# Banded cross-attention and a binarized feed-forward on eight cores: a table filled earlier, a product reordered, and residual and weight sums in cheaper forms

## The chip, the cores and the metric

The kernel runs on all 8 NeuronCores of one Trainium2 chip, in one launch and without any exchange between the cores. The metric is the device time of the slowest core in microseconds (us). A core has five engines that run side by side and meet only at semaphores: TensorE (PE, matmuls and turns), VectorE (DVE), ScalarE (ACT), GpSimd (POOL) and SyncE (SP, which here issues the DMAs).

## The reference, cut to what matters

```python
x = x + xattn(layernorm(x), ctx, ctx, Wq, bq, Wk, bk, Wv, bv, Wo, bo)   # x, ctx: (4, 512, 256)
x = x + ffn(layernorm(x), w1, b1, w2, b2)

# xattn: 16 heads of 16; query i sees the keys j with |i - j| <= 64
scores = q @ k.T / 4;  attn = softmax(scores, masked outside the band)
out = (attn @ v) @ Wo.T + bo

# ffn: hidden 1024; weights binarized, one scale per row
bw = mean(abs(w), axis=1) * sign(w)
out = gelu(x @ bw1.T + b1) @ bw2.T + b2          # exact gelu
```

Everything is float32.

## The kernel before, in words

**Tiling.** Each core takes half a sequence: 256 queries (two tiles of 128) and 320 keys (its half and the band's reach). Everything between the first and the second residual stays on the chip. The 16 heads are handled as four units of four heads; the two halves m = 0, 1 of the 256 features hold two units each. Matmuls in float32 run as two passes each (the page counts each pass as one instruction), those in f32r as one; a float32 value that has to keep its precision in f32r is split into a high and a low part (`n2_hi`, `n2_lo`, `hid_hi`, `hid_lo`) and multiplied twice.

**Order.** There is no scheduler: each engine's list is written out by hand, and semaphores (one for each kind of event, such as `k_ready` or `attn_ready`) tie them. SP issues at the start x, `first` (context and half of Wk), `second` (half of Wq, tables, biases, half of Wv), `rest` (the other halves), bo, w1, w2 and wo, in this order on one queue.

**Head.** PE first runs `keep_busy` (L538 to L540), three products of ones with 512 columns that nobody reads, and then the keys' product (`project`, L545, matmuls at L543) from `first`. DVE and POOL meanwhile compute the layer norm of x: statistics at L401, the power -1/2 on POOL (L237 to L244), `norm1` at L412. PE turns norm1 (L642), ACT and DVE copy it to `norm1_t` (L356, L471), PE forms q. ACT adds the keys' bias (`k_t`, L351). To compute four heads in one product, `k_t` is spread into the block diagonal `k_diag`: three blocks on DVE (L418), one on POOL (L247). After its block POOL clears half of the table `v_ones` (L295), sets its ones (L301) and adds bo to x (`x_bo`, L306). `scores(0)` (L550) waits for both parts of `k_diag` and for q.

**Middle.** A unit's scores lie in three banks. DVE finds their maxima (L431, L441, L443), PE subtracts them with a product (`shift`, L573), ACT takes the exponentials (L340). `v_t` is turned by DVE (L425) and spread into `v_ones` (L196) by POOL and DVE. `context(u)` (L584) multiplies probabilities with `v_ones`, whose columns of ones give the sums for the softmax. The half m = 1 of the value product stands in two parts around `scores(1)` (L662 and L665).

**Output.** DVE divides the context by its sums (`divide`, L448), PE turns it (L614 to L619), ACT adds the value bias (L371, L375: `attn`). In the banks `proj_bank` PE adds up x + bo (a product with `ident`, L680), and attn times wo (`attention_out`, L621, float32). DVE takes the statistics of this x1 directly from the bank.

**Sums of w1.** The scale of each row of w1 is its mean absolute value: DVE clears the signs (`abs1`, L488), POOL adds the two halves (`size1`, L321), and PE adds over partitions by products with ones (`total_size`, L627 to L632). Each product has 256 columns and is written at bank column n, so that each one overwrites what the one before left to the right of column n, and only column n is read in the end. These eight products stand behind `attention_out`. Then come the turns of norm2 (L705) and x1 (L698), `hidden` (L719) and `ffn_out` (L734).

## Time and profile before

| | us |
|---|---|
| median of 3 runs (lowest, highest) | 52.4 (52.34, 52.77) |
| the profiled execution | 52.35 |
| its span on the slowest core (core 0) | 50.6 |
| spans of the eight cores | 48.9 to 50.6 |
| PE busy, share of the span | 44.3, 88% |
| DVE, ACT, POOL busy | 29.9, 22.3, 22.8 |

The span runs from a core's first instruction of the program to its last; the rest of the device time lies around it. Busy shares are means over stages that have different limits, so the chain of waits and the timeline tell more than they do. Durations of matmuls include a drain that overlaps the next one; the distance between two starts is what a matmul costs in a row of them.

### The profile page before, as it was taken

The numbers are of one execution on the slowest core, as the hardware profiler recorded it, in microseconds if no ns is written. First come the engines' busy times: TensorE is split into PE (matmuls) and PEld (weight loads), VectorE is DVE, ScalarE is ACT, GpSimd is POOL, SyncE is SP. The second block draws the span as 40 slices with busy tenths as digits, with TensorE's granted clock in tenths as the row PEclk, the third lists the DMA queues.
The fourth block names the chain that finished last, engine by engine and source line by source line (L and its number), as shares of the span: only waits on it lengthen the run. The fifth ranks groups of instructions, "written<-read, shape, count | busy, mean of one in ns | idle before, by whom it ended". The sixth has DMA issues, their size and how long they took to land.

```text
span 50.6 us, 1092 instructions; the slowest of 8 cores (48.9 to 50.6 us)
## 1 busy us (share of the span) xinstructions
PE 44.3 (88%) x422; PEld 34.3 (68%) x422; DVE 29.9 (59%) x76; ACT 22.3 (44%) x42; POOL 22.8 (45%) x49
## 2 busy tenths in 40 slices
PE   1999998668999999978999999979999899999700
PEld 1525055628977859926878777848888899999500
DVE  2819601990799995799982305206770649997510
ACT  3800004230004889943669960057104999960000
POOL 5822704989300999897069900000995001450000
PEclk9999999999999999999999999999999999999999
DMA  0399997999998100000000000000000000000032
GB/s 0 79 275 108 249 309 199 180 318 291 317 395 316 66 0 13 0 0 0 0 0 19 0 0 0 0 0 13 0 6 0 0 0 0 0 0 0 0 129 79
DMA packets 1445, 4.25 MB, mean 84 GB/s; under 512 B 160, under 2 KB 544, under 8 KB 1184
## 3 DMA queue, kind: packets, MB, share of 16 engines
q1 hardware_dynamic: 1440, 4.19, 28.7%
q8 instruction: 3, 0.05, 0.4%
q14 instruction: 2, 0.02, 0.1%
HBM read 3.93 MB, written 0.26 MB: 83 GB/s over the span
## 4 chain that ended last, share of the span: by engine, by line
PE 83%; DVE 5%; issue 3%; ACT 2%; DVEq 0%; ACTq 0%
PE bank L543 13%; PE bank L593 13%; PE bank L540 11%; PE bank L562 9%; PE bank L719 8%; PE bank L629 7%; PE bank L734 7%; PE bank L581 5%; PE bank L622 4%; PE bank L680 2%; DVE part_max L431 2%; DVE y L533 2%; PE bank L569 1%; ACT k_t L351 1%; PE bank L617 1%
## 5 line engine op out<-in xcount | busy, mean ns | idle before, releaser
L431 DVE TRANSPOSE_TENSOR_REDUCE part_max<-bank 128x16 f32<-128x512 f32 (+2 forms) x12 | 6.3, 568 | 2.5 <-PE bank L569 2.5
L593 PE MATMUL bank<-v_ones,probs 128*64 128x68 f32 (+1 forms) x176 | 6.6, 229 | 0.0
L562 PEld LDWEIGHTS bank<-q_t,k_diag 64*128 64x128 f32 x80 | 5.5, 187 | 1.5 <-ACT q_t L351 1.1
L540 PE MATMUL bank<-ones 128*128 128x512 f32 x6 | 5.5, 1088 | 1.1 <-DVE ones L462 1.1
L340 ACT ACTIVATE probs<-bank 128x512 f32<-128x512 f32 (+2 forms) x12 | 5.1, 500 | 2.8 <-PE bank L581 2.8
L593 PEld LDWEIGHTS bank<-v_ones,probs 128*64 128x64 f32 (+1 forms) x176 | 5.4, 127 | 1.3 <-issue 0.6
L562 PE MATMUL bank<-q_t,k_diag 64*128 64x160 f32 (+4 forms) x80 | 5.7, 279 | 0.6 <-ACT q_t L351 0.6
L351 ACT ACTIVATE k_t<-bank,second 128x320 f32<-128x320 f32 x2 | 1.1, 528 | 11.0 <-PE bank L543 11.0
L196 POOL COPY v_ones<-v_t 32x320 f32<-32x320 f32 x6 | 3.6, 607 | 2.1 <-DVE v_t L425 1.9
L247 POOL TENSOR_SCALAR k_diag<-k_t,second 128x320 f32<-128x320 f32 x5 | 2.6, 533 | 4.0 <-ACT k_t L351 4.0
L388 ACT ACTIVATE hid<-bank,second,alpha 128x256 f32<-128x256 f32 x8 | 4.1, 568 | 0.5 <-PE bank L719 0.4
L345 ACT ACTIVATE sign<-w 128x1024 fp32r<-128x1024 f32 x4 | 4.2, 1062 | 0.0
L629 PE MATMUL bank<-ones,size 128*128 128x256 f32 (+1 forms) x20 | 4.1, 349 | 0.0
L540 PEld LDWEIGHTS bank<-ones 128*128 128x128 f32 x6 | 1.8, 328 | 3.2 <-issue 2.1
L241 POOL TENSOR_TENSOR rstd<-mv,eps 128x1 f32<-128x1 f32 x2 | 0.4, 189 | 7.9 <-DVE mv L403 7.9
L734 PE MATMUL bank<-hid_lo,sign 128*128 128x256 f32 x16 | 3.9, 280 | 0.0
L734 PE MATMUL bank<-hid_hi,sign 128*128 128x256 f32 x16 | 3.9, 281 | 0.0
L191 POOL TENSOR_TENSOR hid_lo<-hid,hid_hi 128x256 fp32r<-128x256 f32 x2 | 1.5, 736 | 5.3 <-DVE hid_hi L522 5.3
L629 PEld LDWEIGHTS bank<-ones,size 128*128 128x128 f32 x20 | 3.6, 190 | 0.4
L581 PE MATMUL bank<-max_diag,quad_ones 128*128 128x512 f32 (+1 forms) x12 | 3.3, 387 | 0.5 <-DVE max_diag L443 0.5
L191 DVE TENSOR_TENSOR hid_lo<-hid,hid_hi 128x256 fp32r<-128x256 f32 x6 | 3.4, 570 | 0.2
L719 PE MATMUL bank<-n_hi,sign 128*128 128x256 f32 x16 | 3.2, 292 | 0.1
(89 smaller groups left out, 87.3 us busy)
## 6 DMA issues: line engine op xcount, KB each, us to landing
w<-w_t SPq DMA_DIRECT2D x2, 1024.0 KB, 12.3
first<-ctx_wk SPq DMA_DIRECT2D x1, 448.0 KB, 5.4
rest<-w_rest SPq DMA_DIRECT2D x1, 384.0 KB, 6.7
second<-wq_tables SPq DMA_DIRECT2D x1, 314.0 KB, 5.9
x_in<-x SPq DMA_DIRECT2D x1, 256.0 KB, 3.0
wo<-wo_t SPq DMA_DIRECT2D x1, 256.0 KB, 13.2
y_out<-y SPq DMA_DIRECT2D x2, 128.0 KB, 1.8
bo_row<-bo SPq DMA_DIRECT2D x1, 128.0 KB, 9.0
```

Source lines behind the costliest of these rows:

```text
L191: return eng.tensor_tensor(lo, whole, hi.bitcast(F32), ALU.subtract)
L340: act.activation(probs[:, u, 2 * NQ * n + a:2 * NQ * n + b], score_bank(u, n)[:, a:b], ACT.Exp, scale=SCALE).then_inc(probs_ready, 1)
L345: act.activation(dst.rearrange("p a b -> p (a b)")[:, width * half:width * (half + 1)], w.rearrange("p a b -> p (a b)")[:, width * half:wi ...
L431: own.mark(dve.tensor_reduce(top[:, (2 * NQ * n + a) // KB:(2 * NQ * n + b) // KB], score_bank(u, n)[:, a:b].rearrange("p (a b) -> p a b", ...
L540: pe.matmul(bank[spare_bank][:, :], ones[:, :], part(ones[:, :], [0, 4], [1, P]), start=True, stop=True)
L543: return pe.matmul(to, w[:, c, :], src[:, c, :], start=(c == 0), stop=(c == C - 1))
L562: pe.matmul(score_bank(u, n)[:, at + KB * i0:at + KB * i1], k_diag[rows, m, j, :], q_t[rows, m, KB * i0:KB * i1], start=(k == 0), stop=Fal ...
L581: pe.matmul(to, quad_ones[:, :], top, start=False, stop=True, skip_group_check=True).then_inc(shifted, 1)
L593: return pe.matmul(to[q0 % P:q0 % P + width, at + ROW * side:at + ROW * (side + 1)], probs[:, u, slot + q0:slot + q0 + width], v_ones[:, u ...
L629: ins = pe.matmul(bank[b][:, n:n + width], size[:, P * n:P * (n + 1)], part(ones[:, :], [0, -(-width // P)], [1, min(width, P)]), start=Tr ...
L719: ins = pe.matmul(bank[hidden_bank[n % RING]][:, 0:NQ], sign1[:, c, P * n:P * (n + 1)], (n2_hi, n2_lo)[h][:, c, :], start=(h == 0 and c == 0),
L734: ins = pe.matmul(bank[ffn_bank[c]][:, 0:NQ], sign2[:, n, P * c:P * (c + 1)], (hid_hi, hid_lo)[h][:, n, :], start=(n == 0 and h == 0), sto ...
```

## The change

It has five parts.

1. POOL's clearing of its half of `v_ones` stands among its first instructions, behind `ident` and ahead of `key16` and `quad_ones`; before, it stood behind POOL's first key block.
2. PE turns norm1 ahead of the keys' product, and the third warm-up product has 256 columns instead of 512. ACT copies `norm1_t` ahead of `k_t`. The half of Wv that was a part of `second` is a load of its own, `wv0`, behind `second` in SP's queue.
3. x + bo is split by DVE into f32r parts `x_hi` and `x_lo`, and added to the bank by two f32r products with `ident_r`, a rounded copy of `ident`.
4. The half m = 1 of the value product stands as a whole behind `scores(1)`; DVE forms q of that half ahead of turning v. `abs1` moves on DVE from ahead of the second scores' maxima to behind the split of x + bo. On PE the residual, `attention_out` and the turns of the second half are interleaved by tile, so that a tile of attention is turned once it is divided.
5. The sums of w1 have 128 columns instead of 256.

PE's rows where the kernel starts; `first` is the load with context and Wk, `norm` is norm1, `second` holds Wq and (before) Wv. Before:

```order
L540 MATMUL bank<-ones 128x512 x3
L543 MATMUL bank<-first 128x320 x2
L642 MATMUL bank<-ident,norm 128x128 x4
L543 MATMUL bank<-norm_t,second 128x256 x2
L543 MATMUL bank<-first,second 128x320
```

The same place now:

```order
L548 MATMUL bank<-ones 128x512 x2
L548 MATMUL bank<-ones 128x256
L654 MATMUL bank<-ident,norm 128x128 x4
L552 MATMUL bank<-first 128x320 x2
L552 MATMUL bank<-norm_t,second 128x256 x2
L552 MATMUL bank<-first,wv 128x320
```

The four turns have moved ahead of the keys' product, the last warm-up product is half as wide, and the value product reads `wv0`.

PE's rows from the residual to the first turn of norm2; `size` is size1, `norm` is norm2. Before:

```order
L680 MATMUL bank<-x_bo,ident 128x256 x2
L622 MATMUL bank<-wo,attn 128x256 x2
L617 MATMUL bank<-ident,attn_q 128x128 x2
L622 MATMUL bank<-wo,attn 128x256 x2
L629 MATMUL bank<-ones,size 128x256 x8
L705 MATMUL bank<-ident,norm 128x128 x2
```

And now:

```order
L632 MATMUL bank<-x_hi,ident_r 128x256
L632 MATMUL bank<-x_lo,ident_r 128x256
L636 MATMUL bank<-wo,attn 128x256
L626 MATMUL bank<-ident,attn_q 128x128
L632 MATMUL bank<-x_hi,ident_r 128x256
L632 MATMUL bank<-x_lo,ident_r 128x256
L626 MATMUL bank<-ident,attn_q 128x128
L636 MATMUL bank<-wo,attn 128x256 x3
L643 MATMUL bank<-ones,size 128x128 x8
L719 MATMUL bank<-ident,norm 128x128 x2
```

The residual of each tile is two f32r products, the first tile's turn stands ahead of the second tile's residual, and each sum is half as wide.

DVE's rows from its value copies to the second layer norm's statistics; `inv` and `attn_q` are of the divide. Before:

```order
L196 COPY v_ones<-v_t 32x20x16 x2
L452 RECIPROCAL inv<-bank 128x16
L456 TENSOR_TENSOR attn_q<-bank,inv 128x128 x2
L452 RECIPROCAL inv<-bank 128x8
L456 TENSOR_TENSOR attn_q<-bank,inv 128x128
```

And now:

```order
L196 COPY v_ones<-v_t 32x20x16 x2
L453 RECIPROCAL inv<-bank 128x16
L457 TENSOR_TENSOR attn_q<-bank,inv 128x128 x2
L503 CAST x_hi<-x_bo 128x512
L505 TENSOR_TENSOR x_lo<-x_bo,x_hi 128x512
L508 TENSOR_SCALAR abs<-w 128x2048
L453 RECIPROCAL inv<-bank 128x8
L457 TENSOR_TENSOR attn_q<-bank,inv 128x128
```

Three instructions now stand between the divide of the first half and those of the second.

The diff, cut to its core (declarations of new tiles and semaphores and the host's packing of `wv_t` are left out):

```diff
@@ -36,7 +36,7 @@
 RING = 4
 LO_ON_POOL = (2, 5)
 LAST = 3
-WARM = 3
+WARM = (512, 512, 256)
 
 
 PLACE = {0: 0, 1: 1, 3: 2, 2: 3, 4: 4}
...
@@ -220,6 +220,7 @@
             sp.dma_start(x_in[:, :, :], x).then_inc(x_loaded, 16)
             sp.dma_start(first[:, :, :], ctx_wk).then_inc(first_loaded, 16)
             sp.dma_start(second[:, :], wq_tables).then_inc(second_loaded, 16)
+            sp.dma_start(wv0[:, :, :], wv_t).then_inc(wv0_loaded, 16)
             sp.dma_start(rest[:, :, :, :], w_rest).then_inc(rest_loaded, 16)
             sp.dma_start(bo_row[:, :], bo.partition_broadcast(P)).then_inc(bo_loaded, 16)
             sp.dma_start(w1[:, :, :], w1_t).then_inc(w1_loaded, 16)
@@ -264,6 +265,8 @@
             pool.wait_ge(ones_ready, 1)
             pool.affine_select(ident[:, :], ones[:, :], [[-1, P]], ALU.is_equal, 0.0, base=0,
                                channel_multiplier=1).then_inc(ident_ready, 1)
+            pool.memset(v_ones[:, 2:UNITS, :, :], 0.0).then_inc(v_zeroed_pool, 1)
+            pool.wait_ge(v_zeroed_pool, 1)
             pool.wait_ge(ident_ready, 1)
             pool.wait_ge(quads_cleared, 1)
             pool.wait_ge(keys_cleared, 1)
@@ -292,9 +295,7 @@
 
             pool.wait_ge(k_ready, 1)
             key_block(0, HU - 1).then_inc(k_diag_pool, 1)
-            pool.memset(v_ones[:, 2:UNITS, :, :], 0.0).then_inc(v_zeroed_pool, 1)
             pool.wait_ge(k_diag_pool, 1)
-            pool.wait_ge(v_zeroed_pool, 1)
             pool.wait_ge(v_zeroed, 1)
             for p in range(HU):
                 r = slice(KB * p, KB * (p + 1))
@@ -350,10 +351,10 @@
                 act.wait_ge(made, n)
                 act.activation(dst, src, ACT.Identity, bias=bias).then_inc(ready, 1)
 
+            act.wait_ge(norm1_turned, 1)
+            act.activation(norm1_t[:, 0, :], bank[norm1_bank[0]][:, 0:NQ], ACT.Identity).then_inc(norm1_t_act, 1)
             act.wait_ge(second_loaded, 16)
             add_bias(k_t[:, 0, :], bank[k_bank][:, 0:NK], bk[:, 0:1], k_made, 1, k_ready)
-            act.wait_ge(norm1_turned, 1)
-            act.activation(norm1_t[:, 0, :], bank[norm1_bank[0]][:, 0:NQ], ACT.Identity).then_inc(norm1_t_act, 1)
             add_bias(q_t[:, 0, :], bank[q_bank[0]][:, 0:NQ], bq[:, 0:1], q_made, 1, q0_ready)
             add_bias(k_t[:, 1, :], bank[k_bank][:, 0:NK], bk[:, 1:2], k_made, 2, k_ready)
             exponentials(0)
@@ -462,6 +463,8 @@
             dve.memset(ones[:, :], 1.0).then_inc(ones_ready, 1)
             dve.memset(edge16[:, :], 0.0).then_inc(edges_zeroed, 1)
             dve.memset(v_ones[:, 0:2, :, :], 0.0).then_inc(v_zeroed, 1)
+            dve.wait_ge(ident_ready, 1)
+            dve.tensor_copy(ident_r[:, :], ident[:, :]).then_inc(ident_r_ready, 1)
             dve.wait_ge(x_loaded, 16)
             for t in range(TT):
                 statistics(x_in[:, t, :], stats1, mv1, rstd1, stats1_ready, t)
@@ -480,13 +483,10 @@
             bank_max(1, 1)
             bank_max(1, 2)
             unit_max(1)
-            turn_values(0)
             dve.wait_ge(q_made, 2)
             dve.tensor_scalar(q_t[:, 1, :], bank[q_bank[1]][:, 0:NQ], bq[:, 1:2], None,
                               ALU.add).then_inc(q1_ready, 1)
-            dve.wait_ge(w1_loaded, 16)
-            dve.tensor_scalar(abs1[:, :, :].bitcast(U32), w1[:, :, :].bitcast(U32), 0x7FFFFFFF, None,
-                              ALU.bitwise_and).then_inc(abs1_ready, 1)
+            turn_values(0)
             for u in (2, 3):
                 for n in range(BANKS):
                     bank_max(u, n)
@@ -499,6 +499,14 @@
             i.then_inc(v_ready_dve, 1)
             dve.wait_ge(context_made, 2)
             divide(0, 0, TT)
+            dve.wait_ge(x_bo_ready, 1)
+            own.mark(dve.tensor_copy(x_hi[:, :, :], x_bo[:, :, :]))
+            own.wait()
+            dve.tensor_tensor(x_lo[:, :, :], x_bo[:, :, :], x_hi[:, :, :].bitcast(F32),
+                              ALU.subtract).then_inc(x_split, 1)
+            dve.wait_ge(w1_loaded, 16)
+            dve.tensor_scalar(abs1[:, :, :].bitcast(U32), w1[:, :, :].bitcast(U32), 0x7FFFFFFF, None,
+                              ALU.bitwise_and).then_inc(abs1_ready, 1)
             for t in range(TT):
                 dve.wait_ge(context_made, 4 + t)
                 divide(1, t, 1)
@@ -535,9 +543,10 @@
 
         @block.tensor
         def _(pe):
-            def keep_busy(n):
-                for _ in range(n):
-                    pe.matmul(bank[spare_bank][:, :], ones[:, :], part(ones[:, :], [0, 4], [1, P]), start=True, stop=True)
+            def keep_busy(widths):
+                for n in widths:
+                    pe.matmul(bank[spare_bank][:, 0:n], ones[:, :], part(ones[:, :], [0, n // P], [1, P]),
+                              start=True, stop=True)
 
             def product(to, w, src, c):
                 return pe.matmul(to, w[:, c, :], src[:, c, :], start=(c == 0), stop=(c == C - 1))
@@ -618,6 +627,11 @@
                 if m == 1 or t == TT - 1:
                     ins.then_inc(attn_turned, 1)
 
+            def residual(t):
+                for n, half in enumerate((x_hi, x_lo)):
+                    pe.matmul(bank[proj_bank[t]][:, 0:D], ident_r[:, :], half[:, t, :], start=(n == 0), stop=False,
+                              skip_group_check=True)
+
             def attention_out(t, m):
                 ins = pe.matmul(bank[proj_bank[t]][:, 0:D], attn[:, m, P * t:P * (t + 1)], wo[:, m, :],
                                 start=False, stop=(m == C - 1), skip_group_check=True)
@@ -626,15 +640,13 @@
 
             def total_size(size, b, n, made, last, width):
 
-                ins = pe.matmul(bank[b][:, n:n + width], size[:, P * n:P * (n + 1)],
-                                part(ones[:, :], [0, -(-width // P)], [1, min(width, P)]), start=True, stop=True)
+                ins = pe.matmul(bank[b][:, n:n + width], size[:, P * n:P * (n + 1)], ones[:, 0:width],
+                                start=True, stop=True)
                 if n == last:
                     ins.then_inc(made, 1)
 
             pe.wait_ge(ones_ready, 1)
             keep_busy(WARM)
-            pe.wait_ge(first_loaded, 16)
-            project(bank[k_bank][:, 0:NK], wk0, ctx_in, k_made)
             pe.wait_ge(ident_ready, 1)
             for t in range(TT):
                 pe.wait_ge(norm1_ready, t + 1)
@@ -643,10 +655,13 @@
                                        norm1[:, t, P * c:P * (c + 1)], ident[:, :])
                     if t == TT - 1:
                         ins.then_inc(norm1_turned, 1)
+            pe.wait_ge(first_loaded, 16)
+            project(bank[k_bank][:, 0:NK], wk0, ctx_in, k_made)
             pe.wait_ge(second_loaded, 16)
             pe.wait_ge(norm1_t_act, 1)
             pe.wait_ge(norm1_t_dve, 1)
             project(bank[q_bank[0]][:, 0:NQ], wq0, norm1_t, q_made)
+            pe.wait_ge(wv0_loaded, 16)
             product(bank[v_bank][:, 0:NK], wv[0], ctx_in, 0)
             pe.wait_ge(q0_ready, 1)
             scores(0)
@@ -658,11 +673,10 @@
             pe.wait_ge(k_ready, 2)
             project(bank[q_bank[1]][:, 0:NQ], wq1, norm1_t, q_made)
             shift(1)
-            pe.wait_ge(v_turned, 1)
-            product(bank[v_bank][:, 0:NK], wv[1], ctx_in, 0)
             pe.wait_ge(q1_ready, 1)
             scores(1)
-            product(bank[v_bank][:, 0:NK], wv[1], ctx_in, 1).then_inc(v_made, 1)
+            pe.wait_ge(v_turned, 1)
+            project(bank[v_bank][:, 0:NK], wv[1], ctx_in, v_made)
             shift(2)
             pe.wait_ge(v_ready, 1)
             pe.wait_ge(sums_ready, 1)
@@ -675,22 +689,22 @@
             turn_attention(0, 0)
             turn_attention(0, 1)
             context(3)
-            pe.wait_ge(x_bo_ready, 1)
-            for t in range(TT):
-                pe.matmul(bank[proj_bank[t]][:, 0:D], ident[:, :], x_bo[:, t, :], start=True, stop=False,
-                          skip_group_check=True)
+            pe.wait_ge(x_split, 1)
+            pe.wait_ge(ident_r_ready, 1)
             pe.wait_ge(wo_loaded, 16)
             pe.wait_ge(attn_ready, 1)
-            for t in range(TT):
-                attention_out(t, 0)
-            for t in range(TT):
-                turn_attention(1, t)
+            residual(0)
+            attention_out(0, 0)
+            turn_attention(1, 0)
+            residual(1)
+            turn_attention(1, 1)
+            attention_out(1, 0)
             for t in range(TT):
                 pe.wait_ge(attn_ready, 2 + t)
                 attention_out(t, 1)
             pe.wait_ge(size1_ready, 1)
             for n in range(FC):
-                total_size(size1, alpha1_bank, n, alpha1_made, FC - 1, NQ)
+                total_size(size1, alpha1_bank, n, alpha1_made, FC - 1, P)
 
             def turn_x1(t):
                 pe.wait_ge((x1_act, x1_dve)[t], 1)
```

## Rows read from the trace of the kernel before

**Rows 1.** The page, part 4: the chain that ended last, shares of the span by engine.

```profile
PE 83%; DVE 5%; issue 3%; ACT 2%; DVEq 0%; ACTq 0%
```

**Rows 2.** Timeline of core 0, all engines, 5.5 to 11.6 us; columns: start, us, engine, line, operation.

```profile
5.50 0.93 DVE L412 TENSOR_SCALAR norm<-x_in,mv,rstd 128x256 f32<-128x256 f32 x2 [0.33 <-POOL rstd L243]
...
6.64 1.61 PE L543 MATMUL bank<-first 128*128 128x320 f32 x4
...
8.35 0.53 ACT L351 ACTIVATE k_t<-bank,second 128x320 f32<-128x320 f32 x1 [6.06 <-PE bank L543]
...
8.98 0.54 POOL L247 TENSOR_SCALAR k_diag<-k_t,second 128x320 f32<-128x320 f32 x1 [0.66 <-ACT k_t L351]
...
9.07 2.39 DVE L418 TENSOR_SCALAR k_diag<-k_t,second 128x320 f32<-128x320 f32 x3
...
9.29 1.10 PE L543 MATMUL bank<-norm_t,second 128*128 128x256 f32 x4 [0.61 <-ACT norm_t L356]
...
9.46 1.23 POOL L295 MEMSET v_ones<- 128x1360 f32 x1
...
10.43 0.47 ACT L351 ACTIVATE q_t<-bank,second 128x256 f32<-128x256 f32 x1 [1.28 <-PE bank L543]
...
11.56 1.21 PE L562 MATMUL bank<-q_t,k_diag 64*128 64x128 f32 x16 [0.62 <-ACT q_t L351]
```

**Rows 3.** Line L418 on core 0: count, shortest, median and longest in ns.

```profile
L418 DVE TENSOR_SCALAR k_diag<-k_t,second x3: 369/373/1803, 9.1 to 11.1; 128x320 f32<-128x320 f32 x3
```

**Rows 4.** Line L540 on core 0, then on core 1: shortest, median, longest in ns.

```profile
L540 PE MATMUL bank<-ones x6: 1061/1061/1221, 1.1 to 5.5; 128*128 128x512 f32 x6
...
L540 PE MATMUL bank<-ones x6: 592/958/1223, 1.1 to 5.0; 128*128 128x512 f32 x6
```

**Rows 5.** Timeline of core 0, POOL, 2 to 5 us.

```profile
2.33 0.58 POOL L277 MEMSET quad_ones<- 32x32 f32 x4
...
4.63 0.19 POOL L241 TENSOR_TENSOR rstd<-mv,eps 128x1 f32<-128x1 f32 x1 [1.73 <-DVE mv L403]
```

**Rows 6.** Timeline of core 0, 16 to 24 us.

```profile
16.45 2.05 POOL L247 TENSOR_SCALAR k_diag<-k_t,second 128x320 f32<-128x320 f32 x4 [3.33 <-ACT k_t L351]
...
18.80 1.21 PE L562 MATMUL bank<-q_t,k_diag 64*128 64x128 f32 x16
...
23.01 0.82 PE L581 MATMUL bank<-max_diag,quad_ones 128*128 128x512 f32 x3 [0.53 <-DVE max_diag L443]
```

**Rows 7.** Timeline of core 0, 31 to 40 us.

```profile
31.32 1.13 PE L680 MATMUL bank<-x_bo,ident 128*128 128x256 f32 x4
...
33.89 1.13 PE L622 MATMUL bank<-wo,attn 128*128 128x256 f32 x4 [0.35 <-ACT attn L375]
...
34.85 3.62 PE L629 MATMUL bank<-ones,size 128*128 128x256 f32 x16
...
36.28 0.99 DVE L412 TENSOR_SCALAR norm<-bank,mv,rstd 128x256 f32<-128x256 f32 x2 [0.29 <-POOL rstd L243]
...
38.31 0.38 PE L705 MATMUL bank<-ident,norm 128*128 128x128 f32 x2
...
39.48 0.72 PE L719 MATMUL bank<-n_hi,sign 128*128 128x256 f32 x4
```

**Rows 8.** Timeline of core 0 (first five rows), line L629 (last row).

```profile
18.20 1.38 DVE L488 TENSOR_SCALAR abs<-w 128x2048 uint32<-128x2048 uint32 x1
...
26.80 2.36 POOL L321 TENSOR_TENSOR size<-abs 128x1024 f32<-128x1024 f32 x1
...
27.87 0.49 DVE L456 TENSOR_TENSOR attn_q<-bank,inv 128x128 f32<-128x128 f32 x2
...
30.57 0.21 DVE L452 RECIPROCAL inv<-bank 128x8 f32<-128x8 f32 x1 [2.21 <-PE bank L593]
...
41.34 0.53 PEld L629 LDWEIGHTS bank<-ones,size 128*128 128x128 f32 x4
...
L629 PEld LDWEIGHTS bank<-ones,size x20: 187/190/192, 34.6 to 41.7; 128*128 128x128 f32 x20
```

More of the change, by code:

```diff
@@ L98, in xattn_ffn_kernel @@
         second = sb("second", [P, C_END])
-        rest = sb("rest", [P, 3, C, P])
+        wv0, rest = sb("wv0", [P, C, P]), sb("rest", [P, 3, C, P])
         wo = sb("wo", [P, C, D])
@@ L124, in xattn_ffn_kernel @@
         x_in, x_bo = sb("x_in", [P, TT, D]), sb("x_bo", [P, TT, D])
+        x_hi, x_lo = sb("x_hi", [P, TT, D], F32R), sb("x_lo", [P, TT, D], F32R)
         stats1, mv1, rstd1 = sb("stats1", [P, TT, 6]), sb("mv1", [P, TT, 2]), sb("rstd1", [P, TT])
```

20 lines of the change are left out of this document (10 added, 10 removed).

## The prediction

> **What bounds the kernel now.** The page first: on the slowest core, with its span of 50.6 us, TensorE (PE) holds 83% of the chain that ended last [rows 1]. So a gain must shorten PE's own work on that chain or close one of its gaps. The profiled execution took 52.35 us, 1.75 us more than its span, beside a median of 52.4 us; I count against 52.35 and let the 1.75 us stand. Then the timeline of core 0, engine by engine, at the four places that the change touches.
>
> Head. PE's first real product starts at 6.64 and k_t is ready at 8.35 + 0.53 = 8.88; q_t is ready at 10.90, but the scores start only at 11.56 [rows 2]. The row blames q_t. VectorE's (DVE's) three key blocks end later, at 9.07 + 2.39 = 11.46, and 0.1 us after that PE starts: these blocks end the wait. They need not take 2.39 us. Two of the three took 0.37 us and one 1.80 us [rows 3], and that one spans the POOL key block (8.98 to 9.52) and the POOL memset of v_ones (9.46 to 10.69) [rows 2]: POOL kept DVE out for both.
>
> Second scores. POOL's four key blocks end at 18.50, PE starts at 18.80 behind half of the value product, and 0.53 us are lost later, at 23.01, waiting for DVE's maximum [rows 6].
>
> Output. From 31.32 PE goes through the residual (four passes), attention_out, two turns, a wait of 0.35 us for ScalarE's (ACT's) copy, attention_out again, then 3.6 us of sums of w1 [rows 7]. The statistics of x1 end inside these sums: the second norm2 is ready at 36.28 + 0.99 = 37.27 and the first near 36.8, while PE first turns norm2 at 38.31 [rows 7]. The sums are on the chain, 1.5 us longer than what they cover.
>
> Clock. PEclk says nine tenths or more throughout, but the durations tell what it says nothing of: on core 0 a warm-up pass of 512 columns takes 1061 ns, and six starts from 1.1 to 5.5 us stand 0.85 us apart; on core 1 the shortest takes 592 ns [rows 4]. 0.85 us for 1024 cycles is the lower level, 1.2 GHz; core 1 reached 2.4 GHz about halfway through its six passes, core 0 after all six. Before its clock rose each had kept PE busy without a break from 1.1 us.
>
> **Head, step by step.** The last warm-up product is halved: its two passes take 0.43 instead of 0.85, so PE is free at 1.11 + 0.16 + 4 x 0.85 + 2 x 0.43 = 5.54 instead of 6.40 (0.16 is the slower first start, 1221 against 1061 ns [rows 4]). norm1 comes in two pieces at about 5.9 and 6.43 [rows 2]. Four turns go ahead of the keys' product; they stand 0.11 us apart at the upper level (one lasts 0.27, two together 0.38 [rows 7]), twice that at the lower. The last two start at 6.50 and PE is free at 6.72 (upper) or 6.94 (lower). The product started at 6.64, when `first` landed, so it starts 0.1 to 0.3 later; but norm1_t is copied while it runs, and the q product (1.10 us) follows at once instead of 9.29.
>
> POOL's memset (1.23) moves ahead of its tables, which ended at 2.33 + 0.58 = 2.91 and now end near 4.2; its first rstd starts at 4.63 [rows 5]: covered, with 0.4 us to spare. DVE's new ident_r (at most 0.37, the time of a key block with 320 columns [rows 3]) runs before the statistics that this rstd waits for. wv0 becomes a load of its own: one more issue in SP's queue, ahead of rest, bo, w1, w2 and wo. The bytes in front of each of these are the same as before, so I cost it at nothing; the cover is the transfers already queued, and if it were gone `rest` would be late by one issue, before PE wants it.
>
> Upper level all the way: k product 6.72 to 7.8 (four passes of 0.27), or, as core 0 was slow until about 7.2 (its four passes took 1.61 [rows 2]), 6.94 to 8.15; k_t ready 8.9 as before; POOL's key block holds DVE 0.53 and three blocks follow at 0.29 start to start: 8.9 + 1.35 = 10.25. q_t is ready by 9.8. Scores at 10.35 instead of 11.56: -1.2. The ends for the DVE wait: 1.1 (three times 0.37) and 2.4 (as now); 1.35 is nearest to the rows.
>
> Lower level until q is through: k product 6.94 + 4 x 0.53 = 9.07, ended 9.25; k_t 9.85; key blocks 11.2; q product 9.07 + 4 x 0.43 = 10.8, q_t 11.4; scores at 11.45: -0.1.
>
> Which? After the change PE idles from 5.54 to 5.9 and near 6.4, and works four short turns in between. Cores that had risen by 5.5 are not touched. Core 0, and every core that like it comes late, now has a broken stretch where it had an unbroken one. The kernel's time is that of the slowest of eight, so one late core is enough. I take -0.1.
> The Trainium skill (TensorE: Matmul & The Clock Gate, Part 1) says that the throttled state is the default and activity releases it, and that the moment varies from run to run. The two cores of rows 4 agree with the second half. By the rule a broken warm-up risks a later rise, which makes the sum 49.7; with the clock of the rows kept it would be 48.6.
>
> **Second scores.** Half the value product (0.54 us) moves behind the scores, where PE waits 0.53 us for DVE anyway. Scores can start at 18.56 instead of 18.80, the second side at 18.68 when ACT's exponentials are in: -0.15. DVE turns v after q_t instead of before: POOL's value copies start 0.2 later, but abs1 no longer runs beside them, and context, which wants them, comes only after the third maximum: nothing. If that cover were gone it would cost the 0.2.
>
> **Output.** DVE gets three operations after the first divide, which ends at 27.87 + 0.49 = 28.36: x_hi, x_lo and abs1 (1.38) [rows 8]. The trace shows neither of the first two at this width; normalizing both tiles, as many columns, took 0.99 in two instructions [rows 7], so at most 1.0 each as a bound above, and 0.35 each below, a quarter of abs1's columns at abs1's rate. I take 0.45 for the copy and 0.75 for the difference of two inputs. The three end at 31.0 (30.4 to 31.8); PE needs x_split at 31.32, ready by 30.4 at worst. The divide of 30.57 slips to 31.0 [rows 8], its attn_q to 31.5 (32.3 at worst, 0.2 too late for the turn below). PE: residual 0 at 31.33 (two f32r passes, about 0.34 with the first one's start), attention_out 0.43, turn at 32.10 (attn_q is there), residual 1 0.23, turn at 32.44, attention_out 0.43 to 32.98. ACT's copy of the first turn follows 0.3 us of drain and itself takes less than q_t's 0.47 with twice the columns [rows 2]: done by 32.9, so the wait of 0.35 is gone. attention_out 1 starts at 32.98 instead of 33.89, less a shorter first pass: statistics 1.0 earlier. -1.0.
>
> **Sums.** size1 now waits for abs1 (31.0) plus POOL's 2.36 [rows 8]: 33.4, and 34.2 at worst; PE comes at 33.84. Just covered; behind it in POOL's queue the rstd of x1 is wanted at 34.3. Sixteen passes at 0.216 become 128 columns. The same line with 1 column loads weights 0.113 apart (four in 0.53, one in 0.19: 0.34/3 [rows 8]), and 128 columns take 0.107: so 16 x 0.113 = 1.8 instead of 3.45. End 35.65. But norm2's first piece, 1.0 earlier, is ready at 35.82 and its second at 36.27: the norm ends the wait now. Turns at 35.87, and as the first hidden product came 1.17 after the first turn [rows 7], hidden at 37.05 instead of 39.48: 2.4 for output and sums together, of which the sums give 1.4, not 1.65. From there to the end (8.3 us) PE runs as before.
>
> Sum: 52.35 - 0.1 - 0.15 - 1.0 - 1.4 = 49.7.
>
> **Rivals.**
> B, the clock rises as before (on all cores by 7.2 us). For it: the turns follow each other closely and the idle is under 0.5 us. Against: core 0 had not risen after 4.5 us of full work. The key blocks' gain counts: 49.7 - 1.1 = 48.6. If DVE's blocks stay stuck, now behind POOL's four small memsets, the change doesn't do there what it says: blocks of 2.4 instead of 1.35 make B 49.65.
> The Trainium skill (SBUF — State Buffer, Who interferes with whom) has the port pair of DVE and POOL as an exclusive lock, where the second "fully blocks"; the 1.80 us row agrees. By it only what POOL really runs then can hold DVE, and of the four small memsets two fit between three blocks: B would come out between 48.6 and 49.65.
> C, weight loads bound the sums: one lasts 0.19 us [rows 8], and if 128 columns don't cover it, 16 x 0.19 = 3.0; end 36.9, 1.0 after norm2: 50.7. For it: each sum has weights of its own. Against: 1-column passes stood 0.11 apart. A size1 that comes 1 us late (POOL held by DVE) gives the same time.
> D, slower: the clock stays low until the second scores at 18.8. PE is on the chain nearly without a gap from 11.5 on, so each us at the lower level loses half: (18.8 - 11.5)/2 = 3.65, 49.7 + 3.65 = 53.3. It decides from a rise later than about 16.8. Against: from 6.94 on PE is busy without a break again.
>
> **How the numbers follow.** Forecast 0.50, B 0.30, C 0.16, D 0.04. The range goes from B less 0.3 (key blocks at their lower end, 1.1) to C plus 0.2 (the worst abs1): 48.3 to 50.9; outside lie D and the tails. Changes under 1% (0.5 us), about what a measurement of this kernel can tell from none, need D half way or two losses at once: faster 0.94, same 0.03, slower 0.03.
>
> **What would show it.** Right: key blocks of DVE under 1.5 us together; residual passes 0.12 apart; no ACT wait before attention_out 1; sums near 1.8 us, followed by a short wait for norm2; 0.2 to 0.5 us of gap before the second scores; on at least one core passes of the keys' product 0.53 us apart and scores not before 11.3. Wrong: all cores with 0.27 us apart (B), sums near 3 us or a wait for size1 (C), scores at the lower level (D), or a wait of PE for attn_q behind abs1.

## The result, and the profile after

| | before | after |
|---|---|---|
| median of 4 runs (lowest, highest), us | 52.48 (52.34, 52.77) | 48.75 (48.57, 48.81) |
| ratio, 95% interval | | 0.928 (0.923 to 0.932) |
| the profiled execution, us | 52.35 | 48.81 |
| its span, slowest core, us | 50.6 (core 0) | 47.1 (core 2) |

The kernel became 3.7 us, 7.2%, faster. The forecast was 49.7; the time is that of rival B, 48.6. Where later runs of a kernel contained executions in which a core or two stood some 1.5 us behind the others, its median takes in all of them, and its ratio only the others.

The spans of the cores after, the two ends of the eight:

```profile
core 2: 47.1 us, clock 0.996
...
core 7: 46.5 us, clock 0.997
```

The chain that ended last, after, shares of the span by engine (before: [rows 1]):

```profile
PE 69%; DVE 9%; DMA 7%; POOL 3%; issue 3%; ACT 1%; DVEq 0%; POOLq 0%; ACTq 0%
```

The chain now begins with the load of x, which is the 7% of DMA, where it began with the warm-up products before. DVE's and POOL's shares are the two layer norms, DVE's key blocks and the last additions to y.

Timeline of core 2 after, all engines, the head (columns: start, us, engine, line, operation, and in brackets the engine's idle time before it and what ended it; to be laid beside [rows 2]):

```profile
1.12 4.63 PE L548 MATMUL bank<-ones 128*128 128x512 f32 x6 [1.12 <-DVE ones L463]
...
4.34 0.43 DVE L402 BATCH_NORM_STATS2 stats<-x_in 128x6 f32<-128x256 f32 x1 [1.47 <-DMA x_in<-x]
...
6.03 0.94 DVE L413 TENSOR_SCALAR norm<-x_in,mv,rstd 128x256 f32<-128x256 f32 x2 [0.34 <-POOL rstd L244]
...
6.59 0.87 PE L654 MATMUL bank<-ident,norm 128*128 128x128 f32 x4 [0.83 <-DVE norm L413]
...
7.30 1.24 PE L552 MATMUL bank<-first 128*128 128x320 f32 x4
...
8.38 1.03 PE L552 MATMUL bank<-norm_t,second 128*128 128x256 f32 x4
8.64 0.53 ACT L352 ACTIVATE k_t<-bank,second 128x320 f32<-128x320 f32 x1 [0.87 <-PE bank L552]
...
9.27 0.72 POOL L248 TENSOR_SCALAR k_diag<-k_t,second 128x320 f32<-128x320 f32 x1 [1.75 <-ACT k_t L352]
9.28 1.18 DVE L419 TENSOR_SCALAR k_diag<-k_t,second 128x320 f32<-128x320 f32 x3 [1.36 <-ACT k_t L352]
9.44 0.47 ACT L352 ACTIVATE q_t<-bank,second 128x256 f32<-128x256 f32 x1 [0.27 <-PE bank L552]
...
10.56 1.21 PE L571 MATMUL bank<-q_t,k_diag 64*128 64x128 f32 x16 [0.62 <-DVE k_diag L419]
```

Line L419 on core 2 (shortest, median, longest in ns; before: [rows 3]):

```profile
L419 DVE TENSOR_SCALAR k_diag<-k_t,second x3: 368/389/584, 9.3 to 10.1; 128x320 f32<-128x320 f32 x3
```

Three things show here. The four passes of the keys' product take 1.24 us, not 1.61: the clock was at its upper level (2.4 GHz) by then, on this core and on the other seven. The key blocks end 1.29 us after k_t (9.17 to 10.46); before it was 2.58. And q_t is ready at 9.91, so these blocks still end the wait for the scores, at 10.56. The head is 1.0 us shorter although x landed so late on this core that its statistics start at 4.34 and its norm at 6.03. On core 0 before, they started at 3.81 and 5.50:

```profile
3.81 0.43 DVE L401 BATCH_NORM_STATS2 stats<-x_in 128x6 f32<-128x256 f32 x1 [1.05 <-DMA x_in<-x]
```

The output and the sums of w1, timeline of core 2 after (before: [rows 7]):

```profile
27.06 0.42 DVE L503 CAST x_hi<-x_bo 128x512 fp32r<-128x512 f32 x1
27.51 0.69 DVE L505 TENSOR_TENSOR x_lo<-x_bo,x_hi 128x512 fp32r<-128x512 f32 x1
...
28.11 1.22 DVE L508 TENSOR_SCALAR abs<-w 128x2048 uint32<-128x2048 uint32 x1
...
29.48 2.36 POOL L322 TENSOR_TENSOR size<-abs 128x1024 f32<-128x1024 f32 x1 [3.98 <-DVE abs L508]
...
30.11 0.39 PE L632 MATMUL bank<-x_hi,ident_r 128*128 128x256 f32 x1
...
31.18 0.72 ACT L376 ACTIVATE attn<-bank,second 128x128 f32<-128x128 f32 x2 [2.25 <-PE bank L626]
...
31.34 1.46 PE L636 MATMUL bank<-wo,attn 128*128 128x256 f32 x6
...
32.63 1.95 PE L643 MATMUL bank<-ones,size 128*128 128x128 f32 x16
...
34.06 1.00 DVE L413 TENSOR_SCALAR norm<-bank,mv,rstd 128x256 f32<-128x256 f32 x2 [0.29 <-POOL rstd L244]
...
34.66 0.44 PE L719 MATMUL bank<-ident,norm 128*128 128x128 f32 x2
...
35.90 0.71 PE L733 MATMUL bank<-n_hi,sign 128*128 128x256 f32 x4
```

PE runs from the residual into the sums without a wait, and the sums take 2.0 us instead of 3.6. The account goes from landmark to landmark of PE, in each kernel on its own slowest core:

| stretch | before | after | difference | forecast |
|---|---|---|---|---|
| start to first scores | 11.56 | 10.56 | -1.00 | -0.1 (B: -1.2) |
| to second scores | 7.24 | 7.05 | -0.19 | -0.15 |
| to residual | 12.52 | 12.50 | -0.02 | 0 |
| residual to sums | 3.53 | 2.52 | -1.01 | -1.0 |
| sums to first hidden product | 4.63 | 3.27 | -1.36 | -1.4 |
| to the end of the execution | 12.87 | 12.91 | +0.04 | 0 |

(The last row runs to 52.35 and 48.81; 35.90 + 12.91 = 48.81.) One term is missed, the head's, by 0.9 us, and forecast and result are 0.95 apart.

### The profile page after: what moved, and what is told of

Same layout as the page of the kernel before. It is cut to its first block, busy times and chain, and to the rows that moved or that the text cites. A ratio compares the mean times of both kernels' runs of the same rounds, so it can differ in the third digit from the quotient of the medians.

```text
span 47.1 us, 1098 instructions; the slowest of 8 cores (46.5 to 47.1 us)
## 1 busy us (share of the span) xinstructions
PE 41.2 (87%) x422; PEld 32.7 (69%) x422; DVE 29.8 (63%) x79; ACT 22.6 (48%) x42; POOL 22.2 (47%) x49
## 4 chain that ended last, share of the span: by engine, by line
PE 69%; DVE 9%; DMA 7%; POOL 3%; issue 3%; ACT 1%; DVEq 0%; POOLq 0%; ACTq 0%
PE bank L602 14%; PE bank L571 11%; PE bank L552 11%; PE bank L733 9%; DMA x_in<-x 7%; PE bank L748 7%; PE bank L590 5%; PE bank L636 3%; DVE k_diag L419 3%; POOL rstd L244 2%; DVE norm L413 2%; DVE stats L402 2%; DVE y L541 2%; PE bank L654 2%; PE bank L578 2%
## 5 line engine op out<-in xcount | busy, mean ns | idle before, releaser
L548 PE MATMUL bank<-ones 128*128 128x512 f32 (+1 forms) x6 | 4.6, 946 | 1.1 <-DVE ones L463 1.1
L322 POOL TENSOR_TENSOR size<-abs 128x1024 f32<-128x1024 f32 x1 | 2.4, 2362 | 4.0 <-DVE abs L508 4.0
L196 POOL COPY v_ones<-v_t 32x320 f32<-32x320 f32 x6 | 2.8, 462 | 2.4 <-DVE v_t L426 2.2
L733 PE MATMUL bank<-n_lo,sign 128*128 128x256 f32 x16 | 3.0, 282 | 0.0
L748 PEld LDWEIGHTS bank<-hid_hi,sign 128*128 128x128 f32 x16 | 3.0, 189 | 0.0
```

Of the source, the lines that this page charges most:

```text
L548: pe.matmul(bank[spare_bank][:, 0:n], ones[:, :], part(ones[:, :], [0, n // P], [1, P]), start=True, stop=True)
L733: ins = pe.matmul(bank[hidden_bank[n % RING]][:, 0:NQ], sign1[:, c, P * n:P * (n + 1)], (n2_hi, n2_lo)[h][:, c, :], start=(h == 0 and c == 0),
L748: ins = pe.matmul(bank[ffn_bank[c]][:, 0:NQ], sign2[:, n, P * c:P * (c + 1)], (hid_hi, hid_lo)[h][:, n, :], start=(n == 0 and h == 0), sto ...
```

## The experiments

Times are medians; a ratio is against the kernel before on the same chip, with its 95% interval. All are edits of the changed kernel except the first. The edits are cut to their core ("..."). Experiments 1 to 4 ran on one chip and 5 to 12 on another, so a difference of 0.2 us between the two groups is within the intervals.

**1. The clearing alone moved, in the kernel before.**

```diff
             pool.affine_select(ident[:, :], ...).then_inc(ident_ready, 1)
+            pool.memset(v_ones[:, 2:UNITS, :, :], 0.0).then_inc(v_zeroed_pool, 1)
+            pool.wait_ge(v_zeroed_pool, 1)
...
             key_block(0, HU - 1).then_inc(k_diag_pool, 1)
-            pool.memset(v_ones[:, 2:UNITS, :, :], 0.0).then_inc(v_zeroed_pool, 1)
...
-            pool.wait_ge(v_zeroed_pool, 1)
```

> The kernel before, with only POOL's clearing of its half of v_ones moved to the start. Theory (POOL's memset kept DVE's key blocks waiting, but q is the next to be late): the three DVE key blocks take 1.2 to 1.4 us instead of 2.4 and none lasts over 0.8 us; the scores start when q_t is there, near 11.0 instead of 11.56 us on the slowest cores; time 51.9 us, half of the head's gain. Rival (the four small memsets that now follow POOL's key block keep DVE waiting as long): blocks still over 2.2 us, 52.4 us.

Measured: 52.1 against 52.5, ratio 0.992 (0.989 to 0.996). Of the twelve executions two stand apart and are not in the ratio: 53.9, with one core at 52.2, and 57.4, with cores 0 and 1 at 55.7 and 55.4 and mean clocks of 0.84. Neither was profiled. Timeline of core 4 of this kernel:

```profile
9.00 1.22 DVE L418 TENSOR_SCALAR k_diag<-k_t,second 128x320 f32<-128x320 f32 x3
...
10.37 0.47 ACT L351 ACTIVATE q_t<-bank,second 128x256 f32<-128x256 f32 x1 [1.28 <-PE bank L543]
...
10.90 0.85 PE L562 MATMUL bank<-q_t,k_diag 64*128 64x128 f32 x10
```

The blocks are done at 10.22, but now the scores wait for q_t (10.84). The edit halves the blocks' time and is worth 0.4 us alone, 0.2 less than expected. More is not to be had while q_t comes this late: on the slowest core (1) the scores start at 11.69, 0.05 after q_t.

**2. The clearing back behind POOL's key block, in the changed kernel.**

```diff
-            pool.memset(v_ones[:, 2:UNITS, :, :], 0.0).then_inc(v_zeroed_pool, 1)
-            pool.wait_ge(v_zeroed_pool, 1)
...
             key_block(0, HU - 1).then_inc(k_diag_pool, 1)
+            pool.memset(v_ones[:, 2:UNITS, :, :], 0.0).then_inc(v_zeroed_pool, 1)
...
+            pool.wait_ge(v_zeroed_pool, 1)
```

> The changed kernel, with only the clearing put back behind POOL's first key block. Theory: one DVE key block lasts about 1.8 us again, the three end 2.4 us after k_t, scores start 1.1 us later, 49.9 us. Rival (the turns ahead of the keys' product are what brought the head forward): within 0.4 us of the changed kernel, below 49.2 us.

Measured: seven executions, three at 49.8 (49.78 to 49.85) and four at 50.9 to 51.6; ratio of the three 0.950 (0.945 to 0.954). Line L419 and POOL's clearing on core 1 of this kernel:

```profile
L419 DVE TENSOR_SCALAR k_diag<-k_t,second x3: 386/579/1426, 8.9 to 9.7; 128x320 f32<-128x320 f32 x3
...
9.53 1.40 POOL L296 MEMSET v_ones<- 128x1360 f32 x1
```

The long block is back (1426 ns beside 368 in the changed kernel), and with it 1.0 to 1.1 us. POOL's clearing reads nothing, and DVE still cannot pass it. Who waits depends on the starts. In the changed kernel POOL's block and DVE's first start together at 9.27 and 9.28; DVE's takes its usual 0.39 and POOL's 0.72 instead of its 0.54 [rows 2], and DVE's second then takes 0.58. On core 4 of experiment 1, where POOL's block started 0.09 us ahead of DVE's first, POOL's took its 0.54 and DVE's first 0.63. The Trainium skill (SBUF — State Buffer, Who interferes with whom) says that of DVE in its two-port modes and GpSimd, the one that issues first has the shared ports for the whole instruction. The rows agree where the starts are 0.09 us apart; where they are 0.01 apart they show that one waits for the other, and not which issued first. What the four long executions are, experiment 5 takes up.

**3. The turns behind the keys' product again, short warm-up kept.** This asks what the order on PE is worth, and whether the short turns behind the warm-up endanger the clock.

```diff
             keep_busy(WARM)
+            pe.wait_ge(first_loaded, 16)
+            project(bank[k_bank][:, 0:NK], wk0, ctx_in, k_made)
             pe.wait_ge(ident_ready, 1)
...
-            pe.wait_ge(first_loaded, 16)
-            project(bank[k_bank][:, 0:NK], wk0, ctx_in, k_made)
```

ACT's copy of `norm1_t` moves behind `k_t` with it.

> The changed kernel, with the turns of norm1 and ACT's copy back behind the keys' product. Theory (with the key blocks freed, q is the next to be late on cores whose context lands late, but cores whose x lands late gain): scores start near 10.8 us on cores with late context and 9.5 us on cores with late x; the slowest core decides, 49.0 us, +0.25. Rival (the order is worth the whole second half of the head's gain): 49.3 us or more. Rival (it is worth nothing): 48.7 us.

Measured: 50.62, with one execution at 48.97, four at 50.4 to 50.8 and one at 52.55. The expectation was missed by 1.6 us. In the four of 50.4 to 50.8, which were not profiled, one or two cores have spans of 48.6 to 49.0. The profiled execution is the 52.55; its core 4 has a mean clock of 0.933 and a span of 50.8 us beside 45.8 to 47.4 on the others. PE on that core:

```profile
1.12 4.19 PE L548 MATMUL bank<-ones 128*128 128x512 f32 x6 [1.12 <-DVE ones L463]
7.56 1.96 PE L552 MATMUL bank<-first 128*128 128x320 f32 x4 [2.24 <-DMA first<-ctx_wk]
...
10.98 2.04 PE L552 MATMUL bank<-norm_t,second 128*128 128x256 f32 x4 [0.61 <-DVE norm_t L474]
...
14.02 1.65 PE L571 MATMUL bank<-q_t,k_diag 64*128 64x128 f32 x16
```

Here the keys' product waits 2.24 us for `first`. The trace's clock record on this core rises to full at 4.73, falls to half at 8.14 and rises again at 14.97: the four q passes of 256 columns take 2.04 instead of 1.03 us, and scores start at 14.02. In the changed kernel the turns, which need x and not `first`, stand in the time in which this PE waited for `first`. That this is what spares it such a core is argued from this one profile; that the order alone does not cost 1.9 us is shown by experiment 6.

**4. The changed kernel with the full warm-up.**

```diff
-WARM = (512, 512, 256)
+WARM = (512, 512, 512)
```

> The changed kernel, with the third warm-up product at 512 columns again. Theory (the clock rises by about 7 us with or without it, and the turns wait for norm1 and not for PE on cores with late x): 48.8 us, no difference that can be measured; on every core the keys' product runs at the upper level. Rival (the break in PE's work had cost a later rise on some core of the timed runs): faster, 48.5 us or less. Rival (the longer warm-up holds up the turns): 49.1 us.

Measured: 48.79 (48.67 to 49.25), ratio 0.931 (0.927 to 0.934), no core behind in six executions. In the profiled execution the clock of the eight cores rises between 4.56 and 7.34 us. The half product saved nothing.

**5. The changed kernel once more.** The edit is none.

> The changed kernel as it is, to see its runs beside the others'. In the run with the memset put back, core 6 had the broken stretch of PE's work that the prediction spoke of, and its clock rose only after the keys' product. Theory (this is chance and meets the changed kernel too): most runs at 48.6 to 48.9 us, some, up to half, near 49.8 us, the sum that the prediction made for a late rise. Rival (it came from the memset's place): all runs within 48.5 to 49.0 us.

Measured: 48.60, 48.60, 48.68, 49.89, 50.05, 50.17, a median of 49.29 beside 52.59 before; ratio of the first three 0.925 (0.918 to 0.931). In the last three, one or two of the eight cores have spans of 48.0 to 48.4 while the other cores have 46.0 to 47.0. They were not profiled; the two executions of the same kind that were are in experiments 2 (core 6) and 8 (core 4). There PE on the late core:

```profile
4.70 1.06 PE L548 MATMUL bank<-ones 128*128 128x256 f32 x2
6.38 1.12 PE L654 MATMUL bank<-ident,norm 128*128 128x128 f32 x4 [0.62 <-DVE norm L413]
7.29 2.34 PE L552 MATMUL bank<-first 128*128 128x320 f32 x4
9.42 1.49 PE L552 MATMUL bank<-norm_t,second 128*128 128x256 f32 x4
...
11.65 1.21 PE L571 MATMUL bank<-q_t,k_diag 64*128 64x128 f32 x16 [0.20 <-DVE k_diag L419]
```

The four passes of the keys' product take 2.34 us, nearly twice the 1.24 of the upper level, and the clock record rises at 10.35. This is the forecast's late rise, on a single core. Of the 23 executions with the short warm-up and the turns ahead (the first four, and experiments 2, 5 and 8) eleven were of the long kind, by 1.0 to 1.8 us; of the 30 with the full warm-up and the turns ahead (4 and 9 to 12) none. With the full warm-up and the turns behind, single executions do stand apart (53.9 and 57.4 in experiment 1, 49.74 in experiment 6, up to 57.05 in the kernel before), so the full warm-up alone is no guarantee.

**6. The turns behind the product, full warm-up.** The edits of 3 and 4 together.

> The turns behind the keys' product, and the third warm-up product at 512 columns. Theory (the order alone is worth 0.2 to 0.5 us on cores with late context, and what made the run with the shorter warm-up worse was a late rise of the clock in PE's idle time before the keys' product): 49.0 to 49.2 us, runs within 0.4 us of each other. Rival (the order itself is what costs): 50.4 to 50.7 us again.

Measured: 49.2 (48.96 to 49.74), ratio 0.938 (0.932 to 0.944): 0.4 over experiment 4, since the scores wait for q_t again (on core 3 it is ready at 10.80). That is the order's own worth once the clearing is early; the intervals of the two ratios, 0.932 to 0.944 and 0.927 to 0.934, overlap a little, so its size is rough. The clearing in turn is worth 0.4 while q_t comes late (experiment 1) and 1.1 once it does not (experiment 2): each edit of the head gains in full only with the other. By this path the head would gain 0.8, by the account above 1.0; the 0.2 between them were not traced.

**7. A shorter warm-up still**, to bring about the late rise instead of waiting for it.

```diff
-WARM = (512, 512, 256)
+WARM = (512, 256)
```

> The changed kernel with warm-up products of 512 and 256 columns only, so that PE is free near 4 us and idle until norm1. Theory (the rise needs PE's work ahead of the keys' product): on most cores the passes of the keys' product stand 0.53 us apart and the scores start 1.1 us later or more, 49.8 to 50.5 us. Rival (the turns and the product themselves bring the clock up in time): 48.8 us.

Measured: 50.28 (49.99 to 50.69), ratio 0.957 (0.952 to 0.963). PE on core 0, then on core 2, of the same execution:

```profile
6.87 1.12 PE L654 MATMUL bank<-ident,norm 128*128 128x128 f32 x4 [2.82 <-DVE norm L413]
7.78 2.34 PE L552 MATMUL bank<-first 128*128 128x320 f32 x4
...
12.14 1.10 PE L571 MATMUL bank<-q_t,k_diag 64*128 64x128 f32 x14 [0.46 <-DVE k_diag L419]
...
6.11 0.87 PE L654 MATMUL bank<-ident,norm 128*128 128x128 f32 x4 [2.06 <-DVE norm L413]
6.82 1.24 PE L552 MATMUL bank<-first 128*128 128x320 f32 x4
...
10.25 1.21 PE L571 MATMUL bank<-q_t,k_diag 64*128 64x128 f32 x16
```

Six cores rise at 9.5 to 10.7 us, after a warm-up that ended at 4.05 and idle time of 1.8 us or more, and reach the scores at 11.2 to 12.1; cores 2 and 6 run the turns at the upper level and reach them at 10.2. The medians are 1.5 us apart (50.28 and 48.79), and that is what a late rise costs when some core has one in every execution. The mean granted clock of a core does not tell the two levels apart here: cores 4, 5 and 7, at the lower level until 10.3 to 10.7, have a mean of 1.000. The passes do. The Trainium skill (TensorE: Matmul & The Clock Gate, Part 1) says that the throttled state is the default and activity releases it, at a moment that varies; these eight cores, with one program and rises from before 6.1 to 10.7 us, agree.

**8. The sums with 256 columns again.**

```diff
-                total_size(size1, alpha1_bank, n, alpha1_made, FC - 1, P)
+                total_size(size1, alpha1_bank, n, alpha1_made, FC - 1, NQ)
```

> The changed kernel with the sums of w1 at 256 columns. Theory: sixteen passes 0.216 us apart instead of 0.11, 3.5 us, and as norm2 had been waited for only 0.2 us the first turn comes 1.4 us later: 50.1 us. Rival (the sums are hidden behind the norm): 48.7 us.

Measured: 50.01 and 50.05 in the two executions without a late core, ratio 0.951 (0.943 to 0.960); 51.1 to 51.7 in the other four. The sums on core 4:

```profile
33.71 3.62 PE L643 MATMUL bank<-ones,size 128*128 128x256 f32 x16
37.16 0.38 PE L719 MATMUL bank<-ident,norm 128*128 128x128 f32 x2
```

They take 3.62 us again and PE goes on without a wait for norm2: +1.4 over the 48.6 to 48.7 of experiment 5 without a late core. The term of the sum is confirmed.

**9 to 11. The residual, the order of the output, the second scores**, each undone on the version with the full warm-up, so that no late core disturbs the comparison. First the residual in float32; DVE's `x_hi` and `x_lo` are gone, and PE waits for `x_bo_ready`:

```diff
-                for n, half in enumerate((x_hi, x_lo)):
-                    pe.matmul(bank[proj_bank[t]][:, 0:D], ident_r[:, :], half[:, t, :], ...)
+                pe.matmul(bank[proj_bank[t]][:, 0:D], ident[:, :], x_bo[:, t, :], start=True, ...)
```

> From here on the third warm-up product has 512 columns in every kernel, so that no core's clock comes late by chance; such a kernel took 48.8 us. This one adds x + bo as a float32 product again, without the split. Theory (PE's own passes are on the chain there): four passes of 0.216 us instead of four of 0.12, with the first ones' starts 0.3 to 0.4 us more, 49.15 us. Rival (a turn or ACT's copy is what PE waits for anyway): 48.8 us.

Measured: 49.62 (49.56 to 49.70), ratio 0.947 (0.943 to 0.951). The float32 form costs 0.8, twice what was expected. Core 1, PE and DVE, of this kernel:

```profile
29.98 0.70 PE L626 MATMUL bank<-x_bo,ident 128*128 128x256 f32 x2
...
32.66 0.43 DVE L402 BATCH_NORM_STATS2 stats<-bank 128x6 f32<-128x256 f32 x1 [2.02 <-PE bank L630]
...
34.75 0.99 DVE L413 TENSOR_SCALAR norm<-bank,mv,rstd 128x256 f32<-128x256 f32 x2 [0.71 <-POOL rstd L244]
...
35.35 0.44 PE L713 MATMUL bank<-ident,norm 128*128 128x128 f32 x2 [0.50 <-DVE norm L413]
```

In the same kernel POOL's two powers of the second layer norm:

```profile
33.66 1.07 POOL L244 TENSOR_TENSOR rstd<-rstd,minus_half 128x1 f32<-128x1 f32 x2
```

From the residual to the statistics it is 2.68 us beside 2.29 (30.11 to 32.40 after), +0.4, which is what PE's passes were expected to cost. Another 0.4 lies further on: norm2 starts 2.09 after the statistics instead of 1.66. The first power, which norm2 waits for, ends at 34.22. In the changed kernel norm2 starts 0.11 after it, on every core; here it starts 0.53 to 0.54 after it, on every core, just when POOL's second power has ended (34.73 on core 1). In the changed kernel norm2 runs beside that power. Why it does not here was not tried and stays open.

Then the output by kind instead of by tile:

```diff
-            residual(0)
-            attention_out(0, 0)
-            turn_attention(1, 0)
-            residual(1)
-            turn_attention(1, 1)
-            attention_out(1, 0)
+            for t in range(TT):
+                residual(t)
+            for t in range(TT):
+                attention_out(t, 0)
+            for t in range(TT):
+                turn_attention(1, t)
```

> Full warm-up, and residual, attention_out and the turns by kind for both tiles, as before the change, but with the f32r residual. Theory (ACT's copy of the turned tile is waited for again): a wait of 0.3 to 0.4 us ahead of the second attention_out, which starts 0.5 us later, 49.3 us. Rival (the f32r passes alone made the gain there): 48.8 us.

Measured: 49.27 (49.18 to 49.41), ratio 0.941 (0.936 to 0.945): +0.5. PE on core 0 has the wait of [rows 7] again, with the same length:

```profile
31.85 1.13 PE L636 MATMUL bank<-wo,attn 128*128 128x256 f32 x4 [0.35 <-ACT attn L376]
```

And the second scores with what stood around them before, `abs1` included:

```diff
+            turn_values(0)
             dve.wait_ge(q_made, 2)
...
-            turn_values(0)
+            dve.wait_ge(w1_loaded, 16)
+            dve.tensor_scalar(abs1[:, :, :].bitcast(U32), ...)
...
+            pe.wait_ge(v_turned, 1)
+            product(bank[v_bank][:, 0:NK], wv[1], ctx_in, 0)
             pe.wait_ge(q1_ready, 1)
             scores(1)
-            pe.wait_ge(v_turned, 1)
-            project(bank[v_bank][:, 0:NK], wv[1], ctx_in, v_made)
+            product(bank[v_bank][:, 0:NK], wv[1], ctx_in, 1).then_inc(v_made, 1)
```

> Full warm-up, and in the second scores' stage everything as before the change: the value product split around the scores, v turned ahead of q, abs1 ahead of the maxima. Theory: the scores start 0.1 to 0.2 us later after the second shift and abs1 costs nothing, 48.95 us. Rival (abs1 holds DVE when the first maximum is due): 49.2 us or more. Rival (no part of it matters): 48.8 us.

Measured: 49.01 (48.80 to 49.24), ratio 0.935 (0.931 to 0.939): +0.2, with an interval that overlaps that of experiment 4 (0.927 to 0.934). PE's wait for the maximum is back too:

```profile
21.97 0.82 PE L590 MATMUL bank<-max_diag,quad_ones 128*128 128x512 f32 x3 [0.53 <-DVE max_diag L444]
```

**12. One step on: POOL's key block given to ACT**, full warm-up. ACT is idle between k_t and q_t, and a block on ACT cannot hold DVE if only POOL and DVE exclude each other.

```diff
-            key_block(0, HU - 1).then_inc(k_diag_pool, 1)
-            pool.wait_ge(k_diag_pool, 1)
+            pool.wait_ge(tables_ready, 1)
...
             add_bias(k_t[:, 0, :], bank[k_bank][:, 0:NK], bk[:, 0:1], k_made, 1, k_ready)
+            act.wait_ge(k_ready, 1)
+            act.activation(k_diag[:, 0, :, KB * (HU - 1):KB * HU], k_t[:, 0, :].rearrange("r (j k) -> r j k", k=KB),
+                           ACT.Identity, scale=head_mask[:, HU - 1:HU]).then_inc(k_diag_pool, 1)
```

> Full warm-up, and POOL's key block of the first half made by ACT between k_t and q_t, so that POOL holds up none of DVE's blocks. Theory (the exclusion of DVE by POOL still costs 0.2 to 0.3 us of the three blocks' 1.2): blocks of 0.37 us each, 0.95 together, scores when q_t is there, 0.15 to 0.2 us earlier, 48.6 us. Rival (q_t, now behind the block on ACT, comes later than the blocks came): 48.8 us or more.

Measured: 48.58 (48.48 to 48.77), ratio 0.927 (0.923 to 0.931). Core 0:

```profile
9.25 0.56 ACT L358 ACTIVATE k_diag<-k_t,second 128x320 f32<-128x320 f32 x1
...
9.33 0.98 DVE L421 TENSOR_SCALAR k_diag<-k_t,second 128x320 f32<-128x320 f32 x3 [1.36 <-ACT k_t L351]
```

All three DVE blocks take 379 to 385 ns, with ACT's block and even POOL's four small memsets (9.28 to 10.42) beside them: it is the memsets that take longer, up to 0.34 us each, where one beside an idle DVE takes 0.17 (core 1 before). The three blocks take 0.98 us together instead of 1.18. The median is 0.2 under experiment 4, with overlapping intervals, so that this gain rests on the traces more than on the times: from k_t to the scores it is 1.19 us on core 0 here and 1.38 in experiment 4. Against the kernel before it is 48.58 to 52.35 on the same chip, at the level of the changed kernel's best executions (48.6 on that chip), and no core is late in six.

## Why the prediction was right or wrong, point by point

- **Head, the step that failed: which clock.** "Core 0, and every core that like it comes late, now has a broken stretch where it had an unbroken one. [...] I take -0.1." In the four runs of the result no core came late: the passes of the keys' product stand at the upper level on all eight cores of the profiled one. The term was -1.0, so B held. The mechanism itself exists: experiment 7 brings it about and pays 1.5 us, profiled executions of experiments 2 and 8 show it on one core each, and the changed kernel's three longer executions, at 49.9 to 50.2, have the spans that go with it. What was wrong was to take it for the likelier (0.50 against B's 0.30) because one core of the kernel before had not risen by 5.5 us. Such a core comes or doesn't from one execution to the next: in none of the first four, in three of the six later ones, which at 49.9 to 50.2 are nearer to the forecast than to B. That the result came at 48.75 and not there was in part chance.
- **Head, without the clock:** B's -1.2 was -1.0. The key blocks took 1.29 after k_t where 1.35 was put (the lock works both ways: DVE held POOL first). What was missing were the loads. On core 2 the norm came 0.5 later than on core 0 before, because x landed later, and with the turns ahead the chain hangs on it. On core 0 after, the norm came as before, but PE waited for `first` and started the product at 7.12 instead of the 6.72 that was put; its scores start at 10.48:

```profile
7.12 1.34 PE L552 MATMUL bank<-first 128*128 128x320 f32 x4 [0.22 <-DMA first<-ctx_wk]
```

The sum let `first` land no later than PE came for it.
- **POOL's memset ahead of its tables, ident_r, wv0:** no cost, as put. POOL's tables end at 4.10 and its first rstd comes at 5.16. `ident_r` took 0.18, not the bound of 0.37.
- **Second scores:** -0.19 for -0.15; experiment 11, which undoes it, costs 0.2.
- **Output:** -1.01 for -1.0. x_hi 0.42 (put: 0.45), x_lo 0.69 (0.75), and abs1 1.22 instead of 1.38, with POOL idle beside it (before, POOL's key blocks ran beside it until 18.50 [rows 6]). The wait for ACT is gone, and comes back with the old order (experiment 10, +0.5). The size of the residual's part was right on PE (0.4), though its sign, passes 0.12 apart, was half seen: x_lo starts 0.22 after x_hi, and the next pass 0.12 after x_lo. Experiment 9's other 0.4 is not explained.
- **Sums:** -1.36 for -1.4. The sums took 1.95 with the last drain, the first norm2 ended the wait 0.1 later (34.66), as said: the sums were overtaken by the norm. Experiment 8 gives the 1.4 back. Rival C fell with it: sixteen passes start 0.11 apart, each with weights of its own, so loads of 0.19 don't bound them.
- **D, slower:** fell in the result. Its kind of clock was profiled once, on one core of experiment 3 (rise at 14.97), in a kernel whose PE waited 2.24 us for `first`. Two executions that were not profiled, 57.4 in experiment 1 and 57.05 of the kernel before, with cores at mean clocks of 0.84 and 0.87, may be of this kind or another; what brought them about is open.

Undone one by one the parts cost: sums 1.4, clearing 1.1 (of which the order of the turns is a condition), residual 0.8, order of the output 0.5, second scores 0.2. That is 4.0 for a gain of 3.7; the surplus is near experiment 9's unexplained 0.4, which is no part of the account of the result.

## What to carry to other kernels

Where two engines share ports, look in the trace for the one instruction of a repeated kind that is several times longer than its sisters (1803 ns beside 369): the cure is to move what it overlaps, and the whole gain shows only once the next late input (here q_t) moves too (0.4 us alone, 1.1 with it). Where filler work raises TensorE's clock, as here, let it last until real work can follow: half a product saved there saved nothing, and eleven of 23 executions were 1.0 to 1.8 us longer, with a core or two behind the others. Where cores differ by chance, forecast both times with a chance each, and time the kernel often enough to see both.
